# Fourier stage in a new order, router inside the attention's first steps, and three smaller moves in an eight-layer network

**Profiler page.** The page is one execution under the profiler, slowest core; times in us unless marked ns, Lnnn a source line. Parts: engine busy times, 40 slices in busy tenths (PEclk is TensorE's granted clock), DMA queues, the critical chain, the costliest instruction groups (busy, mean ns, idle before and its releaser), DMA issues. The chain is left out here.

```text
span 2455.2 us, 67707 instructions
## 1 busy us (share of the span) xinstructions
PE 2145.5 (87%) x21623; PEld 1268.2 (52%) x21637; DVE 1822.4 (74%) x4585; ACT 1465.5 (60%) x3719; POOL 678.3 (28%) x1207
## 2 busy tenths in 40 slices
PE   4999999986999886665899999999999968998688
PEld 3777777753455454432445555555555534444355
DVE  6778877745899357773889999999999756775554
ACT  2555555532688523222778888888888826776331
POOL 3111111101442000002343444444444235660110
PEclk9999999997899897766899999999999968999899
DMA  4000000002343000002434444444444213330000
GB/s 148 9 2 2 2 2 2 2 1 65 118 129 107 2 1 1 1 0 67 130 116 129 129 129 129 129 130 130 128 131 128 67 62 109 107 113 31 5 14 18
DMA packets 195122, 167.12 MB, mean 68 GB/s; under 512 B 15382, under 2 KB 173944, under 8 KB 194936
## 3 DMA queue, kind: packets, MB, share of 16 engines
q1 hardware_dynamic: 194936, 164.74, 21.2%
HBM read 85.36 MB, written 77.63 MB: 66 GB/s over the span
## 5 line engine op out<-in xcount | busy, mean ns | idle before, releaser
L777 DVE TENSOR_REDUCE a_rowmax<-a_psS 128x2 f32<-128x512 f32 x1536 | 962.1, 683 | 189.3 <-PE a_psS L569 184.8
L715 ACT ACTIVATE a_probs<-a_psT 128x512 f32<-128x512 f32 x1536 | 829.6, 602 | 208.9 <-PE a_psT L576 208.5
L569 PE MATMUL a_psS<-stackk,stackq 49*128 49x256 bf16 x3072 | 505.2, 282 | 49.8 <-DMA stackq<-a_negmaxT 15.5
L576 PE MATMUL a_psT<-stackq,stackk 51*128 51x256 bf16 x3072 | 481.2, 275 | 3.2 <-ACT a_probs L715 2.9
L621 PE MATMUL a_psO<-a_probs,values 128*32 128x256 f32 x6144 | 415.5, 388 | 2.1 <-ACT a_probs L715 2.1
L569 PEld LDWEIGHTS a_psS<-stackk,stackq 49*128 49x128 bf16 x3072 | 222.3, 96 | 307.4 <-DVE a_rowmax L777 121.1
L621 PEld LDWEIGHTS a_psO<-a_probs,values 128*32 128x32 f32 x6144 | 161.3, 109 | 147.4 <-issue 57.5
L576 PEld LDWEIGHTS a_psT<-stackq,stackk 51*128 51x128 bf16 x3072 | 218.2, 95 | 24.8 <-ACT a_probs L715 12.1
L1055 ACT ACTIVATE a_probs<-a_psS,a_negmax 128x256 f32<-128x256 f32 x256 | 121.7, 475 | 182.0 <-DVE a_negmax L1079 182.0
L836 POOL COPY a_xcur<-xT 128x256 f32 (+1 forms) x96 | 38.1, 396 | 581.0 <-ACT values L733 390.9
L941 POOL TENSOR_TENSOR a_vr<-a_v,a_rsum 128x256 f32<-128x256 f32 x128 | 79.5, 621 | 388.8 <-DVE a_rsum L1125 335.8
(11 more groups left out here) (297 smaller groups left out, 3911.7 us busy)
## 6 DMA issues: line engine op xcount, KB each, us to landing
a_scratch<-a_parts SPq DMA_DIRECT2D x192, 192.0 KB, 2.3
stackq<-a_scratch SPq DMA_DIRECT2D x192, 192.0 KB
stackk<-a_scratch SPq DMA_DIRECT2D x192, 192.0 KB
a_scratch<-a_parts SPq DMA_DIRECT2D x192, 128.0 KB, 2.3
a_scratch<-a_parts SPq DMA_DIRECT2D x192, 64.0 KB, 1.9
stackq<-a_negmaxT SPq DMA_DIRECT2D x192, 8.0 KB
out<-x SPq DMA_DIRECT2D x8, 256.0 KB, 2.3
stackk<-mask_dram SPq DMA_DIRECT2D x64, 8.0 KB
```

The lines of the kernel that those rows point to most:

```text
L569: return pe.matmul(psS[score_bank(s, u)[0]][:, t * SEQ:(t + 1) * SEQ], stackq[r:r + MAX_ROW, b, pr, t * P:(t + 1) * P], stackk[r:r + MAX_R ...
L576: return pe.matmul(psT[shifted_bank(s, u)[0]][:, t * SEQ:(t + 1) * SEQ], stackk[r:r + ZERO_ROW, b, pr, t * P:(t + 1) * P], stackq[r:r + ZE ...
L715: act.activation(probs[:, h, :], psT[shifted_bank(s, u)[0]][:, :], ACT.Exp, scale=w.exp_scale).then_inc(exp_done, 1)
L777: dve.tensor_reduce(rowmax[:, s.parity(1), u, :], psS[score_bank(s, u)[0]][:, :].rearrange("p (t k) -> p t k", t=2), AX_X, ALU.max).then_i ...
```

**Timings so far.**

| | us |
|---|---|
| median of 3 runs | 2454.14 |
| lowest and highest | 2452.52, 2454.62 |
| profiled execution, own time | 2456.93 |
| its span in the profile | 2455.2 |
| PE, DVE, ACT, POOL busy | 2145.5, 1822.4, 1465.5, 678.3 |
| 960 to 1040 us, in the Fourier stage: PE, DVE, ACT busy of 80 | 49.86, 58.32, 22.99 |
| 1100 to 1160 us, router and first steps behind it: PE, DVE, ACT busy of 60 | 31.48, 21.52, 14.11 |
| 60 to 75 us, first attention: PE, DVE busy of 15 | 15.00, 11.61 |

**Computes.**

```python
x = x + _L0_attn_ref(_layernorm(x), ...)       # 16 heads of 64; ends with "return z @ W_o.T + b_o"
x = x + _L0_ffn_ref(...)
x = x + _L1_attn_ref(...)
x = x + _L1_ffn_ref(...)
x = x + _L2_attn_ref(...)                      # Fourier attention
x = x + _L2_ffn_ref(...)                       # 4 experts, top 2 by a router
x = x + _L3_attn_ref(...)                      # rotary
x = x + _L3_ffn_ref(...)

def _L2_attn_ref(x, Wq, Wk, Wv):
    q, k, v = x @ Wq.T, x @ Wk.T, x @ Wv.T
    fk = jnp.fft.rfft(k, axis=-1); fk = fk / (jnp.abs(fk) + EPS)
    fq = jnp.fft.rfft(q, axis=-1); fq = fq / (jnp.abs(fq) + EPS)
    fv = jnp.fft.rfft(v, axis=-1)
    fkv = jnp.cumsum(fk * fv, axis=-2)
    return x + jnp.fft.irfft(fkv * jnp.conj(fq), n=D, axis=-1)

def _L2_ffn_ref(x, router_w, router_b, wq, bq, wk, bk, wv, bv, wo, bo):
    probs = jax.nn.softmax(x @ router_w + router_b, axis=-1)
    _, top2 = jax.lax.top_k(probs, 2)
    # for each of 4 experts: attention with 16 heads of 8 over the tokens that chose it,
    # added to these tokens with the expert's probability as weight
```

**Change tried.**

- Fourier stage: on TensorE and ScalarE, psC and the copy of `total` move one step earlier (job `s.at + 1`), the projection too (job `s.at + 3`, straight from xT, without GpSimd's copy); `qT` and `total` get two buffers; the two across products and their difference go from VectorE to GpSimd; VectorE does the reciprocal chain first, then x of the job before, straight, power, final and statistics; ScalarE keeps a turned group after its copies and not before.
- Router: no stage of its own; its parts are run by the engines in steps -4, -3 and -2 of the expert attention.
- Start: x is loaded in four parts, the stacks are cleared during the load (stackk on VectorE, stackq on GpSimd), the statistics wait for each part.
- First attention: the output bias is split into three bf16 rows in the first steps and added by a bf16 product.
- Rotary attention: the second projection of q and k moves from slot u = 0 to u = 3, its copy from u = 1 to u = 4. In `sign_mlp` a group is normalised one step earlier.

```diff
@@ fourier_attention, GpSimd
-                if s.has(3):
-                    if s.known(3, 2):
-                        wait_alone(pool, projected, s.n(1, 1, 1), pool_passed)
-                    if s.batch(3) % 2 == 0:
-                        wait_alone(pool, norm.xT_written, s.batch(3) // 2 + 1, pool_passed)
-                    pool.tensor_copy(xcur[:, s.parity(3), :], m.xT16[:, s.batch(3), :]).then_inc(tokens_ready, 1)
+                if s.has(0):
+                    c = s.parity(0)
+                    wait_alone(pool, total_copied, s.n(0, 1, 1), pool_passed)
+                    wait_alone(pool, qT_ready, s.n(0, 1, 1), pool_passed)
+                    if s.known(0, 1):
+                        wait_alone(pool, out_ready, s.n(0), pool_passed)
+                    pool.tensor_tensor(across[:, 0, :], total[:, c, 1, :], qT[:, c, 0, :], ALU.mult).then_inc(across_step, 1)
+                    pool.tensor_tensor(across[:, 1, :], total[:, c, 0, :], qT[:, c, 1, :], ALU.mult).then_inc(across_step, 1)
+                    wait_alone(pool, across_step, s.n(0, 2, 2), pool_passed)
+                    pool.tensor_tensor(final[:, 1, :], across[:, 0, :], across[:, 1, :], ALU.subtract).then_inc(across_ready, 1)
@@ fourier_attention, TensorE
-                if s.has(4) and s.at % 2 == 0:
-                    norm.turn(pe, s.at // 2 + 2)
-                if s.has(0):
-                    a = s.parity(0)
-                    pe.wait_ge(kv_ready, s.n(0, 1, 1))
...
-                    mm.then_inc(total_ready, 1)
-                if s.has(2):
-                    c = s.parity(2)
-                    pe.wait_ge(tokens_ready, s.n(2, 1, 1))
-                    if s.known(2, 1):
-                        pe.wait_ge(kqv_ready, s.n(2))
-                    for t in range(2):
-                        mm = pe.matmul(psP[t][:, 0:3 * F2], xcur[:, c, t * P:(t + 1) * P], w.kqv[:, :], start=True, stop=True)
-                    mm.then_inc(projected, 1)
-                if s.has(0):
-                    pe.wait_ge(final_ready, s.n(0, 1, 1))
-                    if s.known(0, 1):
-                        pe.wait_ge(x_updated, s.n(0))
...
+                if s.has(3):
+                    norm.wait(pe, s.batch(3) // 2)
+                    if s.known(3, 1):
+                        pe.wait_ge(kqv_ready, s.n(3))
+                    for t in range(2):
+                        mm = pe.matmul(psP[t][:, 0:3 * F2], m.xT16[:, s.batch(3), t * P:(t + 1) * P], w.kqv[:, :], start=True, stop=True)
+                    mm.then_inc(projected, 1)
+                if s.has(4) and s.at % 2 == 0:
+                    norm.turn(pe, s.at // 2 + 2)
+                if s.has(1):
+                    a = s.parity(1)
+                    pe.wait_ge(kv_ready, s.n(1, 1, 1))
+                    if s.known(1, 1):
+                        pe.wait_ge(total_copied, s.n(1))
...
+                    mm.then_inc(total_ready, 1)
+                if s.has(0):
+                    pe.wait_ge(final_ready, s.n(0, 1, 1))
+                    pe.wait_ge(across_ready, s.n(0, 1, 1))
+                    if s.known(0, 1):
+                        pe.wait_ge(x_updated, s.n(0))
...
@@ fourier_attention, ScalarE
-                if s.has(4) and s.at % 2 == 0:
-                    norm.keep(act, s.at // 2 + 2)
-                if s.has(0):
-                    act.wait_ge(total_ready, s.n(0, 1, 1))
-                    if s.known(0, 1):
-                        act.wait_ge(final_ready, s.n(0))
-                    act.activation(total[:, :, :], psC[0:FREQS, :], ACT.Copy).then_inc(total_copied, 1)
...
+                if s.has(4) and s.at % 2 == 0:
+                    norm.keep(act, s.at // 2 + 2)
                 if s.has(1):
+                    c = s.parity(1)
                     act.wait_ge(q_turned, s.n(1, 1, 1))
-                    if s.known(1, 1):
-                        act.wait_ge(final_ready, s.n(1))
-                    act.activation(qT[:, :, :], psQ[0:FREQS, :], ACT.Copy).then_inc(qT_ready, 1)
+                    if s.known(1, 2):
+                        act.wait_ge(final_ready, s.n(1, 1, -1))
+                        act.wait_ge(across_ready, s.n(1, 1, -1))
+                    act.activation(qT[:, c, :, :].rearrange("f i t -> f (i t)"), psQ[0:FREQS, :], ACT.Copy).then_inc(qT_ready, 1)
+                    act.wait_ge(total_ready, s.n(1, 1, 1))
+                    act.activation(total[:, c, :, :].rearrange("f i t -> f (i t)"), psC[0:FREQS, :], ACT.Copy).then_inc(total_copied, 1)
@@ fourier_attention, VectorE
-                    dve.wait_ge(kqv_ready, s.n(1, 1, 1))
-                    sq = square[:, :, :].rearrange("p t (c i f) -> p t c i f", c=2, i=2)
-                    dve.tensor_tensor(power[:, :, :, :], sq[:, :, :, 0, :], sq[:, :, :, 1, :], ALU.add).then_inc(power_ready, 1)
-                if s.has(0):
-
-                    dve.wait_ge(total_copied, s.n(0, 1, 1))
-                    dve.wait_ge(qT_ready, s.n(0, 1, 1))
-                    dve.tensor_tensor(straight[:, :, :], total[:, :, :], qT[:, :, :], ALU.mult).then_inc(across_ready, 1)
-                    dve.tensor_tensor(across[:, 0, :], total[:, 1, :], qT[:, 0, :], ALU.mult).then_inc(across_ready, 1)
-                    dve.tensor_tensor(across[:, 1, :], total[:, 0, :], qT[:, 1, :], ALU.mult).then_inc(across_ready, 1)
-                    dve.wait_ge(across_ready, s.n(0, 3, 3))
-                    if s.known(0, 1):
-                        dve.wait_ge(out_ready, s.n(0))
-                    dve.tensor_tensor(final[:, 0, :], straight[:, 0, :], straight[:, 1, :], ALU.add)
-                    dve.tensor_tensor(final[:, 1, :], across[:, 0, :], across[:, 1, :], ALU.subtract).then_inc(final_ready, 1)
...
                     dve.wait_ge(size_ready, s.n(1, 1, 1))
                     dve.tensor_scalar(size[:, :, :, :], size[:, :, :, :], 1e-8, None, ALU.add).then_inc(dve_step, 1)
                     dve.wait_ge(dve_step, s.n(1, 7, 1))
                     dve.reciprocal(inverse[:, :, :, :], size[:, :, :, :]).then_inc(dve_step, 1)
                     dve.wait_ge(dve_step, s.n(1, 7, 2))
-                    for i, part in enumerate((K, Q)):
+                    for i, part in ((1, Q), (0, K)):
                         a = halves(kqv[:, c, :, part])
                         u = dve.tensor_tensor(a, a, inverse[:, :, i, :].unsqueeze(2).to_broadcast([P, 2, 2, FREQS]), ALU.mult)
                         u.then_inc(unit_ready if i else dve_step, 1)
...
@@ behind kv, VectorE
+                if s.has(-1):
+                    b = s.batch(-1)
+                    dve.wait_ge(out_ready, s.n(-1, 1, 1))
+                    dve.wait_ge(norm.x_added, b // 2 + 1)
+                    dve.tensor_tensor(m.x16[:, b, :], psX[:, 0:SEQ], m.x16[:, b, :], ALU.add).then_inc(x_updated, 1)
+                if s.has(0):
+                    c = s.parity(0)
+                    dve.wait_ge(total_copied, s.n(0, 1, 1))
+                    dve.wait_ge(qT_ready, s.n(0, 1, 1))
+                    dve.tensor_tensor(straight[:, :, :], total[:, c, :, :], qT[:, c, :, :], ALU.mult).then_inc(straight_ready, 1)
+                if s.has(2):
+                    dve.wait_ge(kqv_ready, s.n(2, 1, 1))
+                    sq = square[:, :, :].rearrange("p t (c i f) -> p t c i f", c=2, i=2)
+                    dve.tensor_tensor(power[:, :, :, :], sq[:, :, :, 0, :], sq[:, :, :, 1, :], ALU.add).then_inc(power_ready, 1)
+                if s.has(0):
+                    dve.wait_ge(straight_ready, s.n(0, 1, 1))
+                    ...
+                    dve.tensor_tensor(final[:, 0, :], straight[:, 0, :], straight[:, 1, :], ALU.add).then_inc(final_ready, 1)
@@ attention8, TensorE, behind the slots of a step (route is the former router)
                 for g in groups_at.get(s.at, ()):
                     norm.turn(pe, g)
+                if masked and s.at == -3:
+                    route.project(pe)
+                if masked and s.at == -2:
+                    route.count(pe)
@@ attention8, ScalarE
+                if masked and s.at == -3:
+                    route.keep_logits(act)
+                if masked and s.at == -2:
+                    route.keep_mask(act)
@@ attention8, VectorE
+                if masked and s.at == -4:
+                    for g in range(GROUPS):
+                        norm.normalise(dve, g)
+                    route.choose(dve)
@@ attention8, SyncE, between the loads of stackk and of the mask
                 if masked:
+                    if s.at == -2:
+                        route.store_mask(sp)
@@ attention8, TensorE, rotary
                     if u == 0 and s.has(3):
                         project_qk(s, "qk", w.wq, w.wk)
-                        if rotary:
-                            project_qk(s, "qk2", w.wq2, w.wk2)
+                    if u == 3 and s.has(3) and rotary:
+                        project_qk(s, "qk2", w.wq2, w.wk2)
@@ attention64, TensorE
                 if p == L0_PAIRS - 1:
```

(90 more changed lines are left out.)

265 lines of the change are left out of this document (117 added, 148 removed).

**Effect.** Faster: a run takes 2.4% less time than it did.

The changed kernel took 2395.47 us (median of 4 runs, 2392.08 to 2396.23) against 2454.38 us (2452.52 to 2457.36) before: a ratio of 0.9755, 95% interval 0.9741 to 0.9769, or 59 us less. The forecast was 2387 us, within 2364 to 2412.

What follows compares the result with a forecast made beforehand. The prediction took a loop over engines to bound the Fourier stage, which carried most, and TensorE to be full in the bias's stage. Gains of 33 + 16 + 6 + 9 + 3 = 67 us gave 2387 us, between 2364 and 2412.

Steps and rivals of the forecast that it cites:

- Fourier term: Fourier stage: straight and x leave VectorE's loop, three products go to GpSimd; near 30 us plus 3 at the ends, minus 33.
- bias term: First attention's output bias: 64 bf16 records at half of 0.107 us replace 128 f32 records; 9 to 10 us less, minus 9.
- the loop: Fourier stage: a step over several engines falls to about 8.9 us, 9.3 with the groups' share; sixteen times 1.8 us.
- the ends: Fourier stage, outside the repeated steps: 3 us more gained.
- the base: Fourier stage's step before the change: 9.8 us without a normalised group, 12.5 with one, so 11.1 on average.
- gives three products to GpSimd: Fourier stage: the new order takes straight and x out of VectorE's loop and moves three products to GpSimd.
- a way to a slower kernel: GpSimd's products hold VectorE up, over 4 us in each of 16 Fourier steps, 7 in the load: 2465 us; slower 0.02.
- The router: Router inside expert attention: projection, splitting and scratch copies run beside it, router delayed some 3 us; 16 us off.
- The start: Load: the clears move into it, so L188 no longer takes 5.84 us beside GpSimd's clear of stackk; minus 6 us.
- The rotary attention: Second projection's wait, 4.1 us in 140, mostly moves to the turn of the output; minus 3 us.

**Why the sum held while two of its terms missed.**

The change gained 59 us, of which the last stage's earlier normalisation, the router inside the expert attention and the Fourier stage's new order brought 15 to 19 us each; the rest came from the clears in the load (7.8 us) and the bf16 bias (about 4). The forecast was 67 us less, and came out 8 us too large. Its Fourier term was 17 us too large and its bias term 5, and against that stood a gain of 18 us that it did not have at all. That the total fell into the forecast's range of 2364 to 2412 us was luck: with the last stage's edit alone undone the kernel took 2415.5 us, which lies outside it.

**Left out: the last stage.** The list of the change had one short entry for it, a group normalised one step earlier, and the sum had no term. It was worth 18.4 us, the largest of all stages. TensorE turns (transposes) the next group of tokens at the very start of each step; VectorE normalised that group at the end of its own step before, which runs behind TensorE's, so TensorE waited eight times for it, 31.6 us in total of the stage's 184. After the change the wait was 5.4 us, with 8.0 us of a new wait in its place, for the third bf16 part of the normalised tokens (xp). In all, TensorE's idle time in the stage fell by 15.9 us and its busy time by 2.5. With that edit alone undone, the kernel took 2415.5 us in place of 2395.5, and the 31 us of wait came back. The waits were there to be read in the trace of the kernel before: by 19 us into the last stage TensorE had been idle for 9.9 us ahead of the turn, each time until VectorE's normalised tokens came.

**The Fourier stage: the loop right, the ends wrong, and the base too high.** The forecast took 11.1 us per step before and 9.3 after, sixteen times, and 3 us more at the ends: 33 us. The stage gained 15.6. Between the reciprocals of the first and the last batch the mean step was 10.82 us before and 9.36 after, so 15 steps gave 21.8 us. The loop's new length was met within 0.1, as a mean of steps that took 8.3 to 10.5 us. The base was not: it was the mean of one step with a turned group (12.5 us) and one without (9.8), as if every second step had one, but six of the 15 have. The ends did not bring 3 us, they cost 6.2: the first reciprocal came 15.5 us after the stage's start in place of 12.5, and from the last one to the next stage it was 15.2 us in place of 12.1.

The first of the two has a shown cause. In the first steps of the stage ScalarE's copy of the second turned group stands ahead of the first root, from which the first reciprocal is taken. In the new order the turn on TensorE, for which this copy waits, stands behind the second batch's projection (2.9 us); with the turn moved ahead of the projection the first reciprocal came at 11.6 us. The second is read from the timelines and was not tried alone: before, the last batch's first product (straight) started as soon as its sums had been copied, 7.4 us after the start of the last reciprocal; after, it started at 9.2, since VectorE first adds the output of the batch before, and waited 2.8 us for TensorE to bring it. The rest is the last output product, which took 2.04 us at a granted clock of 0.50 in place of 1.16 at 0.98, and GpSimd's share of the products.

**Where the loop's gain came from.** The forecast had 1.8 us off every step. The traces have it mostly in the six steps with a turned group: their sum fell from 74.2 to 58.4 us, that of the nine others from 88.1 to 82.0. Before, the turn stood ahead of the sums over the tokens (psC) on TensorE and waited for VectorE's normalisation, so that the sums started 2.8 us after the kv that they need; in a step without a group they followed at once (the last row):

```profile
967.71 0.29 DVE L1605 TENSOR_TENSOR fft_kv<-fft_cross 128x130 f32<-128x130 f32 x1
...
969.91 1.12 PE L311 MATMUL fft_turned<-identity,fft_xn 128*128 128x128 f32 x4 [2.40 <-DVE fft_xn L297]
...
970.82 1.06 PE L1494 MATMUL fft_psC<-upto,fft_kv 128*65 128x256 f32 x2
...
980.64 0.94 PE L1494 MATMUL fft_psC<-upto,fft_kv 128*65 128x256 f32 x2 [0.63 <-DVE fft_kv L1605]
```

VectorE's wait for the copy of these sums, which the forecast put at 2.36 us in every step, was 3.3 us in five of the six steps with a group. After the change, the turn stands behind the projection and fills time in which TensorE waits for kv, and in the middle of the stage a step with a group is hardly longer than its neighbour: 8.8 against 8.7 us at a granted clock of 0.80 to 0.81, and 10.3 to 10.5 against 9.8 to 9.9 at 0.65 to 0.67. No run takes the new order apart, so this split by steps is read from the traces and not tested.

**GpSimd's part in the Fourier stage.** The forecast listed "gives three products to GpSimd" (two products and their difference) with what shortens the step. It does not. With these products back on VectorE, in the new order, the stage took 167.3 us against 171.2 and the kernel 2391.9 us: VectorE had that time free, waiting for the root, while GpSimd's company stretched its operations (493 ns in place of 426 for the product that leads to the unit values). The forecast named a way to a slower kernel, GpSimd holding VectorE up in each Fourier step as its clear had held one small operation in the load. That is real in kind, but it costs 0.2 to 0.3 us a step and not 4. (At 4 us a step its own terms, 64 and 7 us on top of 2387, give 2458 us and not the 2465 that it gave.) The Trainium skill, "SBUF — State Buffer", section "Who interferes with whom", says that a VectorE instruction with both inputs in SBUF contends with a GpSimd instruction that reads SBUF; by that rule, the trace agrees for the products, which have two such inputs. The small addition to the sizes, with one input, was stretched too, 361 ns in place of 295; the reciprocal, with one, was not (1778 ns either way).

**The router: right in mechanism and size.** Expected were 16 us from projections, splits and scratch copies beside the router; measured were 16.9. With the router back in a stage of its own, router and expert attention took 879.0 us against 863.7, so 15.3 came back (12 to 17 against all kernels with the router inside), and the kernel took 2412.0 us. From the router's first operation to the first scores it was 53.9 us before, 38.5 after and 52.9 with the router back. The router itself was slowed by 4.2 us (33.6 to the mask in place of 29.4), where 3 had been allowed for.

**The start: right in mechanism, a little small.** 6 us were expected, 7.8 measured: 5.7 us from the clear's hold on VectorE (before, one small operation took 5.84 us and ended with GpSimd's clear, at 25.46 and 25.43 us; now it takes 0.18), 1.7 from statistics that start at 10.1 in place of 11.8 us, and 0.5 from these themselves (6.28 us in place of 6.79).

**The bias: right mechanism, size twice too large.** The forecast was 9 us, from 128 f32 records of 0.107 us each. That spacing had been taken from the Fourier stage, from products that use all of the array's columns in turn. Here two products for 64 rows of output each, on different columns, start within 0.01 us of each other, a pair every 0.11 us, so a record took 0.055 us. In all, the stage became 4.5 us shorter; with the f32 product put back alone, 3.8 to 4.4 us came back.

**The rotary attention.** 3 us were forecast from a later second projection, and 1.2 measured, within the spread of equal code (292.3 to 295.9 us in seven kernels), so nothing is shown for it; it was not tried alone. The wait did move as forecast: TensorE's wait for ScalarE's copy at the first projection fell from 16.3 us in the stage to 2.9, and the one at the turn of the output rose from 2.2 to 11.8. The same spread covers the attention with 8-wide heads, which took 3.4 us more with unchanged code and 254.4 to 258.9 in seven kernels.

**What to carry to other kernels.**

Give every entry of a change its own row, the smallest included, and look for the waits of the busiest engine in each stage: in the last one, one operation moved a step earlier on an engine that was busy for half of the time (VectorE, 93 of 184 us) was worth as much as a rewritten stage. In a chain of steps that engines walk in order, ask of each operation moved "behind" something whether it is ahead of something else in the first steps; count the steps from first to last batch apart from the ends, and those with a rare extra job apart from those without. Work taken off an engine that waits in each step gained nothing here.

**What the runs showed of the hardware.**

The granted TensorE clock in the Fourier stage goes up and down between steps of the same work, and the steps with it. Four stretches between reciprocals of the changed kernel (us from the span's start; length; busy us of PE, PEld, DVE, ACT, POOL; granted clock; DMA):

```profile
960.02:970.38 10.36, 7.47 (x28) 5.35 (x28) 6.36 (x16) 3.30 (x9) 2.19 (x4) 0.67 0.00 0
970.38:980.24 9.86, 6.98 (x24) 4.65 (x24) 8.06 (x20) 2.81 (x8) 2.17 (x4) 0.65 0.00 0
980.24:989.04 8.80, 5.92 (x28) 4.35 (x28) 6.35 (x15) 3.29 (x9) 2.17 (x4) 0.81 0.01 3
989.04:997.77 8.73, 5.85 (x24) 3.88 (x24) 8.06 (x20) 2.81 (x8) 2.18 (x4) 0.80 0.00 0
```

The first and the third have the same work, with a turned group, and so have the second and the fourth, without one. At a mean of 0.80 to 0.81 a step takes 8.7 to 8.8 us, at 0.65 to 0.67 it takes 9.9 to 10.4. The old order did not follow the clock like this: its steps without a group took 9.6 to 9.9 us at 0.82 to 0.83, and 9.8 to 10.0 at 0.65 to 0.66. So at the lower clock the new step is no shorter than the old one without a group. The clock over the whole loop was 0.72 before and 0.74 after, and 0.71 to 0.76 in the other three kernels with the same stage, so the shorter loop is not shown to have raised it.

VectorE's clear of stackk took 3.47 us and GpSimd's clear of the equally large stackq 6.93: the trace has the one as 4096 uint32 elements and the other as 8192 bf16 ones, 0.85 ns an element for both. The Trainium skill, "VectorE: DVE Perf Modes", section "Zero memsets can be issued as uint32 (trn2)", says that a memset takes a cycle per element whatever its type, so that a clear of bf16 elements by 4 bytes halves it; by that rule, the trace agrees in that the elements count and not the bytes, though the two clears ran on different engines. It does not agree in the length of a cycle: at the 0.96 GHz that the same page of the Trainium skill gives for VectorE in its opening table, 4096 cycles would be 4.27 us (an estimate from the page's figure), and 3.47 were measured.
